# Attention scores worked out a second time with keys in rows, in place of transposing the attention weights, on eight cores

**Profiler page.** The page is one execution under the profiler, slowest core; times in us unless marked ns, Lnnn a source line. Parts: engine busy times, 40 slices in busy tenths (PEclk is TensorE's granted clock), DMA queues, the critical chain, the costliest instruction groups (busy, mean ns, idle before and its releaser), DMA issues.

```text
span 91.6 us, 1866 instructions; the slowest of 8 cores (88.1 to 91.6 us)
## 1 busy us (share of the span) xinstructions
PE 79.8 (87%) x744; PEld 54.6 (60%) x744; DVE 46.1 (50%) x136; ACT 34.9 (38%) x64; POOL 20.9 (23%) x50
## 2 busy tenths in 40 slices
PE   4959799979969999999999999999599959797850
PEld 1233325648557496477757487747588735795840
DVE  1169976629980463090357490346900459509030
ACT  6113144498595046047004447104554121043220
POOL 6640890019200000000002800000810030792000
PEclk9999999999995555555555555555555555569999
DMA  1959200000000000000000000000000000000303
GB/s 13 276 123 306 85 0 0 0 0 7 0 0 7 0 4 0 7 0 0 0 0 0 0 7 4 0 0 0 0 7 0 0 0 0 0 0 0 122 0 114
DMA packets 1450, 2.48 MB, mean 27 GB/s; under 512 B 161, under 2 KB 418, under 8 KB 1442
## 3 DMA queue, kind: packets, MB, share of 16 engines
q1 hardware_dynamic: 1442, 2.37, 9.6%
HBM read 1.84 MB, written 0.52 MB: 26 GB/s over the span
## 4 chain that ended last, share of the span: by engine, by line
PE 72%; DVE 11%; ACT 6%; DMA 5%; issue 2%; SPq 1%; ACTq 0%
PE ps_t L747 14%; PE ps_o L773 14%; PE ps_s L727 14%; PE ps_s L810 6%; DMA cT<-ctxT_dram 5%; PE ps_t L754 4%; PE ps_o L705 4%; PE ps_s L674 4%; PE ps_o L787 4%; PE ps_o L683 2%; PE ps_t L668 2%; ACT weights L366 2%; DVE weights L526 1%; DVE res L588 1%; ACT vb L320 1%
## 5 line engine op out<-in xcount | busy, mean ns | idle before, releaser
L747 PE MATMUL ps_t<-ident,weights 128*128 128x128 f32 x64 | 15.8, 394 | 2.9 <-ACT weights L366 2.0
L366 ACT ACTIVATE weights<-weights 128x512 f32<-128x512 f32 x16 | 10.1, 628 | 20.8 <-DVE weights L526 20.7
L518 DVE TENSOR_REDUCE s_top<-ps_s 128x8 f32<-128x512 f32 x16 | 10.9, 686 | 12.7 <-PE ps_s L727 12.7
L773 PEld LDWEIGHTS ps_o<-vb,weightsT 128*64 128x64 f32 x256 | 13.8, 206 | 4.8 <-issue 4.0
L747 PEld LDWEIGHTS ps_t<-ident,weights 128*128 128x128 f32 x64 | 10.4, 199 | 8.7 <-issue 6.5
L773 PE MATMUL ps_o<-vb,weightsT 128*64 128x18 f32 x256 | 15.6, 264 | 0.0
L282 POOL TENSOR_TENSOR rstd<-var_eps,minus_half 128x2 f32<-128x2 f32 x4 | 2.8, 701 | 48.7 <-DVE var_eps L463 48.7
L727 PE MATMUL ps_s<-km,qT 32*64 32x256 f32 x128 | 13.2, 548 | 0.0
L526 DVE TENSOR_TENSOR weights<-ps_s,s_top 128x512 f32<-128x512 f32 x16 | 10.9, 680 | 0.0
L320 ACT ACTIVATE weightsT<-ps_t 128x512 f32<-128x512 f32 x16 | 9.4, 586 | 0.8 <-PE ps_t L747 0.5
L727 PEld LDWEIGHTS ps_s<-km,qT 32*64 32x64 f32 x128 | 5.5, 185 | 5.0 <-issue 2.9
(11 more groups left out here) (97 smaller groups left out, 88.6 us busy)
## 6 DMA issues: line engine op xcount, KB each, us to landing
xt<-x_dram SPq DMA_DIRECT2D x2, 256.0 KB, 4.6
cT<-ctxT_dram SPq DMA_DIRECT2D x2, 256.0 KB, 5.4
out_dram<-res SPq DMA_DIRECT2D x2, 256.0 KB, 2.2
a_in<-a_dram SPq DMA_DIRECT2D x1, 256.0 KB, 5.8
bwT<-bwT_dram SPq DMA_DIRECT2D x1, 256.0 KB, 6.5
w_rest<-w_rest_dram SPq DMA_DIRECT2D x1, 132.5 KB, 6.4
w_qk<-w_qk_dram SPq DMA_DIRECT2D x1, 129.0 KB, 3.1
rows<-rows_dram SPq DMA_DIRECT2D x1, 0.5 KB
```

Of the source, the lines that this page charges most:

```text
L366: nc.scalar.activation(w[:], w[:], ACT.Exp, scale=DH ** -0.5).then_inc(weights_ready, 1)
L518: nc.vector.tensor_reduce(s_top[:, f, :], ps_s[f % S_BANKS][:].rearrange("p (m k) -> p m k", k=SEQ), AX_X, ALU.max).then_inc(s_max, 1)
L747: last = nc.tensor.transpose(bank[:, P * a:P * a + P], weights[f % RING][:, P * a:P * a + P], ident[:])
L773: last = mm(ps_o[h % 2][SEQ * b2:SEQ * b2 + SEQ, col:col + 2 * VW], weightsT[f % RING][:, P * (2 * t2 + a) + SEQ * b2:P * (2 * t2 + a) + S ...
```

**Old kernel.**

| what | before |
|---|---|
| time, median of 3 runs | 94.06 us (94.06 to 94.69) |
| span of the profiled execution, slowest core | 91.6 us |
| spans of the 8 cores | 88.1 to 91.6 us |
| TensorE busy | 79.8 us, 87% of the span |
| TensorE weight loads busy | 54.6 us, 60% |
| VectorE busy | 46.1 us, 50% |
| ScalarE busy | 34.9 us, 38% |
| GpSimd busy | 20.9 us, 23% |
| TensorE's share of the chain that ended last | 72% |
| granted TensorE clock, 30 to 70 us | 0.50 |
| granted TensorE clock, 0 to 20 us and after 85 us | 1.00 |

**Reference program.**

```python
h = layernorm(x)                                # x: 128 batches x 64 tokens x 128
q, k, v = h @ Wq + bq, ctx @ Wk + bk, ctx @ Wv + bv
attn = softmax(q k^T / sqrt(8))                 # per head, 64 x 64
x = x + tanh(g0) * ((attn @ v) @ Wo + bo)
h = layernorm(x)
gates = softmax over the top 2 of h[:, 0, :] @ Wr.T
mid = einsum('blh,erh->belr', h, A)
expert_out = einsum('belr,ehr->belh', mid, Bw)
x = x + tanh(g1) * (h + einsum('be,belh->blh', gates, expert_out))
```

**Change tried.** Parts of 256 tokens are now the unit of everything, and each part's four groups fill four PSUM banks at once. The scores with queries in rows serve for the row maxima alone. The maxima, padded with zeros to 32 rows a group, are transposed by two 128 x 128 transposes; then the scores are worked out again into the same banks with keys in rows: first a product that spreads the negated maxima, then 32 products of 64 columns that add the scores to them. The exponential reads PSUM and writes the weights with keys in rows, so that they need no transpose and no subtraction on VectorE. The values (32 columns wide, padded with zeros) are the stationary operand and the weights the moving one; the sums of the weights are a second product, with ones as the stationary operand, spread over 128 x 256, and VectorE takes the reciprocal of the whole of it. The second norm is no longer applied to the tokens ahead of the experts: x is transposed as it is, the experts' first matrix and the router's are centred in the set-up, the identity times tanh(g1) is added to the mixed matrix, and the scale of each token is applied in the last sum. The experts' tail runs in three pieces (parts 0 and 1, part 2, part 3). Some small work moves between ScalarE, VectorE and GpSimd, loads and stores go in parts of 256 tokens, and the weights for queries and keys are loaded from ScalarE's queue.

```diff
--- before.py
+++ after.py
@@ -18,20 +18,18 @@
...
+PART_TILES = 2
+PART_TOK = PART_TILES * P
+PART_B = PART_TOK // SEQ
+PARTS = BATCHES // PART_B
+ALL_TOK = BATCHES * SEQ
...
+            def pick_first_tokens(p):
+                pool.wait_ge(rstd2_ready, p + 1)
+                pool.tensor_tensor(pick[:, p, :, :], rstd2[p][:].rearrange("p (t o) -> p t o", o=1).to_broadcast([P, PART_TILES, 2]),
+                                   ident[:, 0:P:SEQ][:, None, :].to_broadcast([P, PART_TILES, 2]), ALU.mult).then_inc(pick_ready, 1)
...
+            def take_topT(p):
+                act.wait_ge(topT_filled, p + 1)
+                copy(topT[p % 2][:], ps_z[:, 0:PART_TOK], topT_taken)
+            def exp(p):
+                act.wait_ge(st_filled, p + 1)
+                if p >= 2:
+                    act.wait_ge(o_filled, p - 1)
+                for h in range(2):
+                    nc.scalar.activation(wT[p % 2][:, 2 * h:2 * h + 2, :, :].rearrange("p g a q -> p (g a q)"),
+                                         ps_s[:, 1024 * h:1024 * h + 1024], ACT.Exp, scale=DH ** -0.5).then_inc(weights_ready, 1)
...
-            def exp(f):
-                act.wait_ge(s_taken, f + 1)
-                w = weights[f % RING]
-                nc.scalar.activation(w[:], w[:], ACT.Exp, scale=DH ** -0.5).then_inc(weights_ready, 1)
-            def take_weightsT(f):
-                slot = t_slot("w", f)
-                act.wait_ge(t_filled, slot + 1)
-                if f >= RING:
-                    act.wait_ge(o_filled, f - RING + 1)
-                copy(weightsT[f % RING][:], ps_t[slot % 2][:], t_taken)
...
             def masks():
-                dve.wait_ge(consts, 9)
+                dve.wait_ge(consts, 5)
                 nc.vector.tensor_reduce(head_mask[:], ident[:].rearrange("p (g j d) -> p j g d", g=GROUPS, j=GROUP_HEADS), AX_XY, ALU.add).then_inc(masks_ready, 1)
+                nc.vector.tensor_reduce(row_of_32[:], ident[:].rearrange("p (g r) -> p r g", g=GROUPS), AX_X, ALU.add).then_inc(masks_ready, 1)
+                dve.wait_ge(masks_ready, 2)
+                nc.vector.tensor_scalar(spread[:], row_of_32[:, 0:GROUP_HEADS].rearrange("p (j o) -> p j o", o=1).to_broadcast([P, GROUP_HEADS, SEQ]),
+                                        -1.0, None, ALU.mult).then_inc(masks_ready, 1)
...
+            def row_max(p):
+                dve.wait_ge(s_filled, p + 1)
+                dve.wait_ge(top_cleared, min(p + 1, 2))
+                if p >= 2:
+                    dve.wait_ge(topT_filled, p - 1)
+                for g in range(GROUPS):
+                    nc.vector.tensor_reduce(s_top[p % 2][:, :, g, 0:GROUP_HEADS], s_bank(g).rearrange("p (t j k) -> p t j k", t=PART_TILES, k=SEQ),
+                                            AX_X, ALU.max).then_inc(s_max, 1)
...
-            def row_max(f):
-                dve.wait_ge(s_filled, f + 1)
-                nc.vector.tensor_reduce(s_top[:, f, :], ps_s[f % S_BANKS][:].rearrange("p (m k) -> p m k", k=SEQ),
-                                        AX_X, ALU.max).then_inc(s_max, 1)
-            def less_max(f):
-                dve.wait_ge(s_max, f + 1)
-                if f >= RING:
-                    dve.wait_ge(t_filled, t_slot("w", f - RING) + 1)
-                nc.vector.tensor_tensor(weights[f % RING][:].rearrange("p (m k) -> p m k", k=SEQ),
-                                        ps_s[f % S_BANKS][:].rearrange("p (m k) -> p m k", k=SEQ),
-                                        s_top[:, f, :].rearrange("p (m o) -> p m o", o=1).to_broadcast([P, 2 * GROUP_HEADS, SEQ]),
-                                        ALU.subtract).then_inc(s_taken, 1)
...
-            def weight_sums(h):
-                dve.wait_ge(o_filled, PART_FILLS * (h + 1))
-                nc.vector.reciprocal(rden[h // PARTS][:, h % PARTS, :], head_blocks(h)[:, :, DH]).then_inc(rden_ready, 1)
...
+            def normalise_heads(p):
+                dve.wait_ge(o_filled, p + 1)
+                nc.vector.reciprocal(rden[:], ps_o[:, PART_TOK:2 * PART_TOK]).then_inc(rden_ready, 1)
+                dve.wait_ge(rden_ready, p + 1)
+                nc.vector.tensor_tensor(oT[:], ps_o[:, 0:PART_TOK], rden[:], ALU.mult).then_inc(o_normed, 1)
+            def residual(p):
+                dve.wait_ge(y_filled, p + 1)
+                dve.wait_ge(xc_ready, p + 1)
+                nc.vector.tensor_tensor(x1[p][:].rearrange("p t d -> p (t d)"), ps_o[:, 0:PART_TOK],
+                                        xc[p][:].rearrange("p t d -> p (t d)"), ALU.add).then_inc(x1_ready, 1)
...
+            def take_mix(n, half):
+                nb, b0 = MOE_B[n], MOE_FIRST[n]
+                number = wmix_number(n, half)
+                chunks = 512 // (16 * nb)
+                cols = slice(16 * chunks * half, 16 * chunks * half + 16 * chunks)
+                dve.wait_ge(wmix_filled, number + 1)
+                if number == 0:
+                    dve.wait_ge(tg_centre_ready, 1)
+                nc.vector.tensor_tensor(wmix[:, b0:b0 + nb, cols].rearrange("p b (c h) -> p c b h", h=16),
+                                        s_bank(number).rearrange("p (c b h) -> p c b h", b=nb, h=16),
+                                        tg_centre[:, cols].rearrange("p (c o h) -> p c o h", o=1, h=16).to_broadcast([P, chunks, nb, 16]),
+                                        ALU.add).then_inc(wmix_taken, 1)
+            def result(n):
+                bank = s_bank((0, 2, 3)[n])
+                dve.wait_ge(y2_filled, n + 1)
+                for m, p in enumerate(MOE[n]):
+                    dve.wait_ge(rstd2_ready, p + 1)
+                    for t in range(PART_TILES):
+                        col = D * (PART_TILES * m + t)
+                        nc.vector.scalar_tensor_tensor(res[p][:, t, :], bank[:, col:col + D], rstd2[p][:, t:t + 1], x1[p][:, t, :],
+                                                       ALU.mult, ALU.add).then_inc(out_ready, 1)
...
+            def query_scores(p):
+                pe.wait_ge(q_taken, p + 1)
+                pe.wait_ge(k_masked, GROUP_HEADS * (p + 1))
+                if p >= 1:
+                    pe.wait_ge(weights_ready, 2 * p)
+                for t in range(PART_TILES):
+                    for g in range(GROUPS):
+                        rows_of = slice(GROUP_ROWS * g, GROUP_ROWS * g + GROUP_ROWS)
+                        for b2 in range(2):
+                            b = 2 * t + b2
+                            last = mm(ps_s[SEQ * b2:SEQ * b2 + SEQ, 512 * g + 256 * t:512 * g + 256 * t + 256],
+                                      qT[p % 2][rows_of, SEQ * b:SEQ * b + SEQ],
+                                      km[p % 2][rows_of, b, :, :].rearrange("p j k -> p (j k)"), start=True, stop=True)
+                last.then_inc(s_filled, 1)
+            def maxima_T(p):
+                pe.wait_ge(s_max, GROUPS * (p + 1))
+                pe.wait_ge(q_taken, p + 1)
+                for t in range(PART_TILES):
+                    last = nc.tensor.transpose(ps_z[:, P * t:P * t + P], s_top[p % 2][:, t, :, :].rearrange("p g r -> p (g r)"), ident[:])
+                last.then_inc(topT_filled, 1)
+            def key_scores(p):
+                pe.wait_ge(topT_taken, p + 1)
+                if p == 0:
+                    pe.wait_ge(masks_ready, 3)
+                for a in range(GROUP_PAIRS):
+                    for g in range(GROUPS):
+                        rows_of = slice(GROUP_ROWS * g, GROUP_ROWS * g + GROUP_ROWS)
+                        mm(ps_s[:, 512 * g + PART_TOK * a:512 * g + PART_TOK * a + PART_TOK],
+                           spread[rows_of, 2 * a:2 * a + 2, :].rearrange("p j k -> p (j k)"), topT[p % 2][rows_of, :],
+                           start=a == 0, stop=False)
+                for a in range(GROUP_PAIRS):
+                    for b in range(PART_B):
+                        for g in range(GROUPS):
+                            rows_of = slice(GROUP_ROWS * g, GROUP_ROWS * g + GROUP_ROWS)
+                            col = 512 * g + PART_TOK * a + SEQ * b
+                            last = mm(ps_s[:, col:col + SEQ], km[p % 2][rows_of, b, 2 * a:2 * a + 2, :].rearrange("p j k -> p (j k)"),
+                                      qT[p % 2][rows_of, SEQ * b:SEQ * b + SEQ], start=False,
+                                      stop=a == GROUP_PAIRS - 1 and b == PART_B - 1)
+                last.then_inc(st_filled, 1)
+            def times_v(p):
+                pe.wait_ge(weights_ready, 2 * (p + 1))
+                pe.wait_ge(v_taken, 4 * (p + 1))
+                if p == 0:
+                    pe.wait_ge(c_ready, 1)
+                    pe.wait_ge(wr_ready, 1)
+                    pe.wait_ge(pair_ready, 4)
                 else:
...
+                    pe.wait_ge(x1_ready, p)
+                for b in range(PART_B):
+                    for a in range(GROUP_PAIRS):
+                        for g in range(GROUPS):
```

(198 more changed lines are left out.)

771 lines of the change are left out of this document (331 added, 440 removed).

**Effect.** Faster: a run takes 11.9% less time than it did.

The changed kernel took 84.72 us (median, 82.95 to 87.29) against 94.38 us: it is faster by 9.7 us, and below the range of the forecast, which had expected it to be slower. Some executions of any of these kernels run in a slower state, and over the fast ones alone (82.95 and 83.87 us after) the ratio is 0.881, 95% interval 0.871 to 0.892, where the two medians give 0.898.

A forecast was written before the change was run, and what follows sets the result against it. TensorE, busy almost without a gap at half clock, was taken to set the pace: 94.1 - 2.5 (start) + 1.5 (tail) + 1.5 (waits) + 1.5 (partly serial loads) = 96 us, range 88 to 106.

The forecast's parts named there:

- The work of a part: TensorE's loop at half clock: 12.6 us a part before, 12 to 12.5 us after if the second scores' weight loads overlap.
- partly serial loads: Second scores' 64 weight loads: about 3 us a part overlapped, 7.5 us one after another; 1.5 us added in all.
- The waits in the loop: Between parts, waiting for maxima and exponentials adds 1 to 2 us in sum.
- The start: Ahead of the loop: first scores start 2 to 3 us earlier, since only 256 tokens are awaited.
- The tail: Behind the last product with the values: 1 to 2 us longer than 16.5 us, though the norm ahead of the router goes.
- 64 more instructions for mixing: In the tail: extra mixing instructions counted among the reasons it becomes 1 to 2 us longer.
- The way to the other side: Whole kernel: loads overlap fully, eight-way scores hold, each part saves 1.5 us and the early start stays: 90 us.
- eight-way first scores: First scores in the loop: four groups of rows instead of two at a time, from 4.0 to about 2.0 us.

**Why the prediction was wrong.**

**The main cause of the outcome is TensorE's granted clock in the loop.** The loop is the time from the first scores to the last product with the values. The prediction found TensorE at half clock there (0.50 from 30 to 70 us), took that for given, and priced a part of 256 tokens at it both before and after. That step failed. The loop fell from 56.2 to 48.5 us (mean of 8 cores), and its granted clock rose from 0.70 to 0.89. The kernel before, with nothing changed but that each product with the values moved 18 to 144 columns in place of 18 under the same loads, took 84.8 us in place of 94.4, with a loop of 46.4 us at full clock: about the whole gain of the change, out of two lines that add work. The changed kernel with four kinds of its products made narrower under the same loads had less to do; its loop fell back to a clock of 0.73 and took 50.8 us, and the whole 86.2 us.

What the clock is worth shows in one execution of the kernel before, without any edit. From the third to the ninth product with the values, core 0, at half clock from 27.2 us on, took 23.1 us; core 1, at full clock until 47.0 us, took 15.6. Core 0:
```profile
26.56 0.65 PE L773 MATMUL ps_o<-vb,weightsT 128*64 128x18 f32 x16
...
49.70 1.05 PE L773 MATMUL ps_o<-vb,weightsT 128*64 128x18 f32 x16
```
Core 1:
```profile
30.96 0.65 PE L773 MATMUL ps_o<-vb,weightsT 128*64 128x18 f32 x16
...
46.57 0.69 PE L773 MATMUL ps_o<-vb,weightsT 128*64 128x18 f32 x16
```

**Why the clock was low before.** It was not for want of busy time, and gaps do not explain it. From 30 to 40 us TensorE's busy time on the slowest core was 10.00 us of 10.00 at a clock of 0.50. The busy row does not show how many columns a product moves: here 18 behind a load of 64. With wider products it was busy 8.69 us of 10.00 in that stretch (core 1), at 1.00. The loop of each kernel, mean of 8 cores:

| | loop, us | granted clock in it | TensorE idle in it, us |
|---|---|---|---|
| before | 56.2 | 0.70 | 4.0 |
| before, product with the values wider | 46.4 | 1.00 | 5.8 |
| changed | 48.5 | 0.89 | 6.8 |
| changed, idle stretches filled with 73 small products that nothing reads | 46.7 | 0.95 | 2.0 |
| changed, four kinds of products narrower | 50.8 | 0.73 | 6.5 |

Idle time does not sort these rows by clock; with the same loads, more columns moved raised it (row 2) and fewer lowered it (row 5). The changed kernel turns the product with the values round (the values are loaded, 32 columns, and 64 columns of weights are moved) and adds products of 256 columns for the sums and the maxima. It also takes out the transposes of the weights. That alone does not account for its clock: with all of them in place the clock was full in row 2, and with none of them it fell in row 5. Idle stretches matter as well: with them filled the changed kernel's mean clock went from 0.858 to 0.963. A first, smaller narrowing (two kinds of products) left it at 0.856, so which of the products hold the clock up stays open.

The Trainium skill, TensorE: Matmul & The Clock Gate, section "What's actually happening", says that the default state is throttled and that activity releases the throttle. By that rule, the trace agrees: more to move raised the clock in the kernel before (0.746 to 0.961 over the whole span), and products put into the gaps of the changed kernel raised it from 0.858 to 0.963. The same section speaks of how busy the engine has been; here the busy time of the profile alone, 10.00 of 10.00 at 0.50, does not tell the clock.

**The work of a part: priced right at half clock.** A part's scores, transposes and product with the values cost 12.6 us before at half clock, and the prediction gave 12 to 12.5 us after if the loads overlap. The changed kernel with its inputs loaded in the order of the kernel before ran its first part at half clock on the slowest core; first scores, maxima, their spreading, second scores, product with the values and sums took 2.02 + 0.64 + 2.09 + 3.53 + 1.94 + 1.94 = 12.2 us. The largest of them, for which the prediction had about 3 us if its loads overlap:
```profile
20.68 3.53 PE L722 MATMUL ps_s<-qT,km 32*128 32x64 f32 x64
```
At full clock the six come to 6.8 us a part (1.12 + 0.44 + 1.15 + 1.91 + 1.10 + 1.05) against 7.4 before (2 x 1.09 + 4 x 0.66 + 4 x 0.65), from the rows of the result and from these of the kernel before:
```profile
22.78 1.09 PE L727 MATMUL ps_s<-km,qT 32*64 32x256 f32 x16
23.80 0.66 PE L747 MATMUL ps_t<-ident,weights 128*128 128x128 f32 x4
24.39 0.65 PE L773 MATMUL ps_o<-vb,weightsT 128*64 128x18 f32 x16
```
The 1.5 us that the sum held for partly serial loads was too much: the 64 weight loads of the second scores overlap. They took 1.99 us in all, at 0.19 us each, and the products 1.91 us at full clock. The Trainium skill, TensorEngine Tiling (Array Packing), section "Key Properties", says that different tiles can load and multiply in parallel; the 1.99 us agree.

**The waits in the loop: too few.** The prediction put 1 to 2 us for waits for maxima and exponentials between parts. TensorE's idle time in the loop rose from 4.0 to 6.8 us. The small saving of work goes into it: near equal clock the loop is no shorter, 46.7 us in the changed kernel with its gaps filled (0.95) and 46.4 in the kernel before with the wider products (1.00), which both carry added products. In the part from 34.26 to 46.10 us TensorE waits 1.63 us for row maxima, behind which VectorE's centring of the experts' matrix stands in the chain of work that ended last.

```profile
34.58 0.60 DVE a_sum L486
...
35.20 0.18 DVE a_mean L488
...
35.48 0.14 issue
35.61 1.65 DVE a_c L491 x3
37.26 2.40 DVE s_top L475 x4
```
These are start, duration and what the chain ran through in the changed kernel: the centring takes VectorE from 34.58 to 37.26 us, and only then do the four row maxima of the next part run.

**The start: right in direction, and too small.** The forecast was 2 to 3 us earlier first scores; they came 4.1 us earlier (9.3 against 13.5). With its inputs loaded in the order of the kernel before, the changed kernel began them 1.3 us later. Near equal clock the start is about all that the change brings: 9.2, 46.7 and 19.5 us for start, loop and tail in the changed kernel with filled gaps, 13.2, 46.4 and 19.1 in the kernel before with wider products.

**The tail: right in direction, with a wrong count in it.** Forecast was 1 to 2 us longer; it is 2.4 us longer (22.2 against 19.8). The reciprocal of 256 in place of 32 took 1.76 us in place of 0.36, as forecast. The 64 more instructions for mixing are not there: the trace has 48 in place of 32, and the experts' products behind them fell from 64 to 32. What the remaining 1.0 us consists of was not tried. The clock costs time in both tails, which ran at 0.73 before and 0.74 after: with the idle stretches filled the changed kernel's tail took 19.5 us at full clock, and the mixing of the last part's experts, 16 instructions, took 2.00 us in place of 3.68.

**The sum.** 94.1 - 2.5 + 1.5 + 1.5 + 1.5 gave 96 us. Measured in mean spans: -4.1 for the start, +2.4 for the tail, and -7.7 for the loop in place of the +3.0 that stood there for waits and serial loads. The way to the other side that the prediction named was 90 us, through overlapping loads, eight-way first scores and 1.5 us saved a part. Both conditions came true, but a part saved 0.4 us at half clock and 0.6 at full, not 1.5, and the prediction's own terms with four times 1.5 us make 88.6, not 90. It had no way in which the clock changed, and the clock is where the loop's gain came from.

**What to carry to other kernels.**

Read TensorE's granted clock beside its busy share before any price is taken from a row, and ask whether the change will alter the clock: here TensorE was busy 10.00 us of 10.00 at half clock, and moving more columns under the same loads brought the clock up. When a stage at half clock is full of narrow products behind wide weight loads, try to widen the moved operand or to turn the product round, and first try the cheapest form of that on the kernel as it is: two lines did here about what a rewrite did (84.8 and 84.7 us). Fill waits with idle products only where the clock is seen to fall; here 73 of them, 43 in the tail and 30 ahead of it, gave 6.1 us.

**What the runs showed of the hardware that was not expected.**

- More columns under the same weight loads shortened the kernel: 94.4 to 84.8 us, at a mean clock of 0.96 in place of 0.75.
- The clock fell with TensorE busy all the time: in the changed kernel with four kinds of products narrower it was busy 3.00 us of 3.00 and 3.40 of 3.40 ahead of two falls to half.
- The cost of the wider products was small at full clock: 16 instructions of 126 and 144 columns took 1.14 us and of 18 and 36 columns 0.65 us.
- At full clock four row groups load 128 columns each at one load per 31 ns (64 in 1.99 us); full-row loads of 64 columns came at one per 34 ns (16 in 0.55 us).
- The reciprocal from PSUM costs by its length: 0.36 us for 32, 1.76 us for 256 elements a partition, while the multiplication of 256 that follows takes 0.42 us.
